# A transformer layer on one core: order of the first tiles' projections, place and stages of the expert weights' loads

### Which function is being tuned?

```python
x = x + attention(layernorm(x)); x = x + ffn(layernorm(x))

# attention: 16 heads, query head of 64 (nope) + 64 (rotary)
q = (h @ Wqa) @ Wqb                     # 192 -> 16 * 128
c_kv, k_pe = split(h @ Wkva)            # 64 + 64
q_pe, k_pe = rope(q_pe), rope(k_pe)
k_nope, v = split(c_kv @ Wkvb)          # per head 64 + 128
scores = causal(q_full @ k_full.T * scale)
out = (softmax(scores) @ v) @ Wo

# ffn: logits over 16 experts, the two best of the softmax as weights
y = sum_top2(w_e * (silu(g_e) * u_e) @ w_down[e])      # inner size 176
y = y + (silu(g_s) * u_s) @ shared_down                # inner size 352
```

### Which lines change?

The diff does the following:

- Tiles 0 and 1 are both projected in full ahead of section 0. Each gets a rotary buffer of its own, cut from its own buffer of `qT` (`early_pe`); `pe` serves the tiles from 2 on. In the first section the projections of tile 2 come earlier (`START`).
- The splits of the query weights go by use: the latent part first, then the rotary half (columns from NQ/2), then the other half; before, they went by rows. TensorE waits for each part just ahead of its use. The maxima of the shared weights are taken before those of the query weights; the output weights' maxima and the scales of the other weights, and the splits that use them, come later.
- The raw shared down weights lie in `oT`'s memory, no longer in `ga`. ScalarE's queue, not SyncE's, issues the four expert loads: the first half of wgu ahead of tile 0's copies, the second half in section 0, and wd at its end. Each half of wgu has a semaphore of its own, and the 16 search pieces wait only for what they read and are spread anew over sections 0 to 3.
- In the first section of each batch the turn of the norm of x (`turn_x`) is left out; it is issued in the next section, behind the output's turn, and `load_x` comes behind both.

```diff
@@ -87,14 +87,20 @@
...
               "rope_sum": (1, 2), "rope_hi": (1, 3), "half": (1, 3), "half_hi": (2, 0), "rope_lo": (2, 0), "down": (2, 0)}
+START = {**FIRST_TILE, "pe0": (0, 0), "pe1": (0, 1), "lat": (0, 2)}
 SIDE = [FIRST_TILE, SECOND, MIDDLE, MIDDLE, LONG, LONG, LONG, LONG]
+
+
+def places_in(t):
+
+    return START if t == 0 else SIDE[t % TB]
...
         return False
-    return (k, sub) == (None, None) if not has(t) else SIDE[t % TB][name] == (k, sub)
+    return (k, sub) == (None, None) if not has(t) else places_in(t)[name] == (k, sub)
...
@@ -103,7 +109,7 @@
...
                                                 ("gate", t - 2), ("up", t - 2), ("out", t - 1), ("down", t - 2)) if has(tile)]
-        order += sorted(jobs, key=lambda job: SIDE[t % TB][job[0]]) if has(t) else jobs
+        order += sorted(jobs, key=lambda job: places_in(t)[job[0]]) if has(t) else jobs
     return {job: k for k, job in enumerate(order)}
...
@@ -245,6 +251,7 @@
...
+        w_gu = [sem(f"gate_up_in{k}") for k in range(KD)]
         xin = [sem(f"x_in{k}") for k in range(XS)]
...
@@ -270,24 +277,24 @@
...
         r_wvT, at = cut(ga, at, H, C)
-        r_wsd, at = cut(ga, at, 3, D)
         r_wo, at = cut(gb, 0, H, D)
...
         r_wr, at = cut(gb, at, KD, E)
+        r_wsd, _ = cut(oT[:, :, :, :].rearrange("p a k n -> p (a k n)").bitcast(F32), 0, 3, D)
         r_wq = work[:, 0:KD * (NQ + 2 * C)].rearrange("p (k n) -> p k n", k=KD)
...
         SPLITS = [
-            *((r_wq[:, k, 0:NQ], wq[:, 0, k, 0:NQ], wq[:, 1, k, 0:NQ], P, A_Q) for k in range(KD)),
             (r_wq[:, :, NQ:], wq[:, 0, :, NQ:], wq[:, 1, :, NQ:], P, A_KV),
+            *((r_wq[:, :, a:a + NQ // 2], wq[:, 0, :, a:a + NQ // 2], wq[:, 1, :, a:a + NQ // 2], P, A_Q) for a in (NQ // 2, 0)),
             (r_out, wout[:, 0], wout[:, 1], P, A_O),
...
         ]
-        FIRST = KD + 1
+        FIRST = 3
         wgu_v = wgu.rearrange("e (k p) j -> p k e j", k=KD)
...
@@ -343,6 +350,13 @@
...
+        early_pe = [qT[:, k, :, :].rearrange("p a n -> p (a n)").bitcast(F32)[:, 0:NPE].rearrange("p (h r) -> p h r", r=ROPE)
+                    for k in range(2)]
+
+        def pe_of(n):
+
+            return early_pe[n] if n < 2 else pe
+
         def own_wait(eng):
...
@@ -440,13 +454,15 @@
...
                 i = t % TB if has(t) else None
-                if has(m + 1):
-                    load_x(m + 1)
                 if has(q) and i == 0:
...
                     turn_output(p, 1)
+                if has(m - 1) and i == 1:
+                    turn_x(m - 1)
+                if has(m + 1):
+                    load_x(m + 1)
                 if has(q) and i not in (0, 1):
...
@@ -456,7 +472,7 @@
...
                     turn_x2(p)
-                if has(m):
+                if has(m) and i != 0:
                     turn_x(m)
...
@@ -478,14 +494,11 @@
...
             turn_x(2)
-            turn_keys(0)
-            turn_queries(0)
-            section(-1)
-            sp.wait_ge(s.lo_made, len(SPLITS))
-            for k in range(KD):
-                load(gu_raw[:, k], wgu_v[:, k], s.w_gu)
-            for k in range(2):
-                load(d_raw[0:KE, k], wd_v[:, k], s.w_d)
+            for n in range(2):
+                turn_keys(n)
+                turn_queries(n)
+            load_x(4)
+            turn_x(3)
             for t in range(NT + 2):
...
@@ -789,16 +802,21 @@
...
             pe_.wait_ge(s.c_ready, 1)
-            pe_.wait_ge(s.lo_made, FIRST)
+            pe_.wait_ge(s.lo_made, 1)
             pe_.wait_ge(s.wo_copied, H // 2)
-            side(-2)
-            latent(1)
-            project(1, "pe0", H * NOPE, 512)
-            project(1, "pe1", H * NOPE + 512, 512)
-            first_scores(0)
-            project(1, "q0", 0, 512)
-            project(1, "q1", 512, 512)
+            for n in range(2):
+                latent(n)
+                if n == 0:
+                    pe_.wait_ge(s.lo_made, 2)
+                project(n, "pe0", H * NOPE, 512)
+                project(n, "pe1", H * NOPE + 512, 512)
+                if n == 0:
+                    pe_.wait_ge(s.lo_made, FIRST)
+                project(n, "q0", 0, 512)
+                if n == 1:
+                    first_scores(0)
+                project(n, "q1", 512, 512)
             for t in range(NT + 2):
...
@@ -937,21 +955,21 @@
...
                 act.wait_ge(s.side_made, JOB["lat", n] + 1)
-                if n > 0:
+                if n > 1:
...
                     act.wait_ge(s.ckv_ready, n - KS + 1)
-                copy(pe[:, H, :], f_ps[:, C:2 * C])
+                copy(pe_of(n)[:, H, :], f_ps[:, C:2 * C])
                 copy(ks_sb[:, n % KS, 0, 0:C], f_ps[:, 0:C]).then_inc(s.hi_q, 1)
...
                 act.wait_ge(s.side_made, JOB[f"pe{g}", n] + 1)
-                if n > 0 and g == 0:
+                if n > 1 and g == 0:
                     act.wait_ge(s.rope_done, n)
-                copy(pe[:, 8 * g:8 * g + 8, :], f_ps.rearrange("p (h r) -> p h r", r=ROPE)).then_inc(s.side_free, 1)
+                copy(pe_of(n)[:, 8 * g:8 * g + 8, :], f_ps.rearrange("p (h r) -> p h r", r=ROPE)).then_inc(s.side_free, 1)
...
@@ -963,8 +981,8 @@
...
                 act.wait_ge(s.rot_s, 3 * n + 2)
-                copy(ks_sb[:, n % KS, 0, C:HD], pe[:, H, :])
-                copy(qs[:, 0, :, NOPE:HD], pe[:, 0:H, :]).then_inc(s.rot_s, 1)
+                copy(ks_sb[:, n % KS, 0, C:HD], pe_of(n)[:, H, :])
+                copy(qs[:, 0, :, NOPE:HD], pe_of(n)[:, 0:H, :]).then_inc(s.rot_s, 1)
...
@@ -1055,27 +1073,31 @@
...
                     side(t, k, 3)
+                    if (t, k) == (0, 0):
+                        load(gu_raw[:, 1], wgu_v[:, 1], w_gu[1])
                 side(t, units(t), 0)
+                if t == 0:
+
+                    act.wait_ge(s.lo_made, len(SPLITS))
+                    for k in range(2):
+                        load(d_raw[0:KE, k], wd_v[:, k], s.w_d)
             out_weights(4, H // 2)
-            latent_copies(0)
-            rope_copy(0, 0)
-            rope_copy(0, 1)
-            query_hi(0, 0)
-            query_hi(0, 1)
-
-            act.wait_ge(s.scales, 2)
-            hi_parts(SPLITS[FIRST:FIRST + 2])
-            rope_hi(0)
-            latent_copies(1)
-            rope_copy(1, 0)
-            rope_copy(1, 1)
-            hi_parts(SPLITS[FIRST + 2:])
+
+            load(gu_raw[:, 0], wgu_v[:, 0], w_gu[0])
+            for n in range(2):
+                latent_copies(n)
+                rope_copy(n, 0)
+                rope_copy(n, 1)
+                query_hi(n, 0)
+                if n == 0:
+                    query_hi(n, 1)
+                rope_hi(n)
             exps(0, 0, 0)
             exps(0, 0, 1)
-            query_hi(1, 0)
             query_hi(1, 1)
-            rope_hi(1)
+            act.wait_ge(s.scales, 2)
+            hi_parts(SPLITS[FIRST:])
             for t in range(NT):
...
@@ -1193,6 +1215,8 @@
...
                 largest(amax_kv[:, :], r_wq[:, :, NQ:])
+                for raw, col in ((r_wsg, A_SG), (r_wsd, A_SD), (r_wr, A_R)):
+                    largest(amax[:, col:col + 1], raw.rearrange("p k n -> p (k n)"))
                 for n in range(8):
...
@@ -1208,9 +1232,7 @@
...
-            def other_weights():
-                for raw, col in ((r_wsg, A_SG), (r_wsd, A_SD), (r_wr, A_R)):
-                    largest(amax[:, col:col + 1], raw.rearrange("p k n -> p (k n)"))
+            def out_magnitudes():
                 for n in range(8):
...
@@ -1218,6 +1240,7 @@
...
+            def other_scales():
                 dve.wait_ge(s.amax_reduced, 2)
...
@@ -1228,14 +1251,17 @@
...
-                dve.wait_ge(s.w_gu, 16 * KD)
-                dve.wait_ge(s.w_d, 16 * 2)
+                half = KD * E // E4
+                dve.wait_ge(w_gu[0], 16)
+                if last > half // KD:
+                    dve.wait_ge(w_gu[1], 16)
+                if last > half:
+                    dve.wait_ge(s.w_d, 16 * 2)
                 for n in range(first, last):
...
                     link(ins)
-                    half = KD * E // E4
                     largest(amax[:, A_GU:A_GU + 1], amax_e[:, 0:half])
...
@@ -1268,14 +1294,15 @@
...
                 dve.wait_ge(s.rope_s, 6 * n + 6)
-                dve.tensor_tensor(pe, pe, rope_cos(n), ALU.mult).then_inc(s.rot_s, 1)
+                pe_n = pe_of(n)
+                dve.tensor_tensor(pe_n, pe_n, rope_cos(n), ALU.mult).then_inc(s.rot_s, 1)
                 dve.wait_ge(s.rot_s, 3 * n + 1)
-                dve.tensor_tensor(pe, pe, rot2, ALU.add).then_inc(s.rot_s, 1)
+                dve.tensor_tensor(pe_n, pe_n, rot2, ALU.add).then_inc(s.rot_s, 1)
...
                 dve.wait_ge(s.rot_s, 3 * n + 3)
-                dve.tensor_tensor(ks_sb[:, n % KS, 1, C:HD], pe[:, H, :], ks_sb[:, n % KS, 0, C:HD], ALU.subtract)
-                dve.tensor_tensor(qs[:, 1, :, NOPE:HD], pe[:, 0:H, :], qs[:, 0, :, NOPE:HD], ALU.subtract).then_inc(s.rope_done, 1)
```

(42 more changed lines are left out.)

### What does the profiler show before the change?

The page is one execution under the profiler, slowest core; times in us unless marked ns, Lnnn a source line. Parts: engine busy times, 40 slices in busy tenths (PEclk is TensorE's granted clock), DMA queues, the critical chain, the costliest instruction groups (busy, mean ns, idle before and its releaser), DMA issues.

```text
span 1898.7 us, 45991 instructions
## 1 busy us (share of the span) xinstructions
PE 1554.0 (82%) x16418; PEld 1103.5 (58%) x16419; DVE 1312.9 (69%) x2964; ACT 1030.9 (54%) x2344; POOL 980.7 (52%) x1580
## 2 busy tenths in 40 slices
PE   8545788999868999998699999968999996389980
PEld 3123556766646666666467766655766674256660
DVE  1445886787758877887587787867877885245556
ACT  1323555666545666666476666655666663256660
POOL 3023666656457776644686665646676224134440
PEclk9767898999989999999899999998999998699995
DMA  5056431222234432113533323143541201633327
GB/s 160 0 143 138 74 72 44 46 54 54 53 68 90 87 60 54 35 34 61 96 77 65 60 56 58 31 89 59 91 68 37 47 15 41 157 110 105 100 77 266
DMA packets 333653, 143.96 MB, mean 76 GB/s; under 512 B 277168, under 2 KB 328403, under 8 KB 333398
## 3 DMA queue, kind: packets, MB, share of 16 engines
q1 hardware_dynamic: 318550, 117.33, 30.2%
q0 software_dynamic: 6912, 16.83, 2.7%
q10 hardware_dynamic: 8000, 7.23, 1.3%
HBM read 46.78 MB, written 29.53 MB: 40 GB/s over the span
## 4 chain that ended last, share of the span: by engine, by line
PE 50%; DVE 22%; issue 8%; ACT 7%; DMA 6%; POOL 5%; SPq 3%; DVEq 1%; ACTq 0%; POOLq 0%
PE of_ps L590 23%; PE s_ps L590 15%; PE t_ps L746 10%; DVE pT L1458 6%; DVE smax L1429 3%; ACT pT L899 2%; DVE smax L1433 2%; DMA wd_sb<-wd 2%; DVE nmax L1440 1%; DMA oT<-os_ 1%; POOL xn L576 1%; DVE nmax L1437 1%; ACT probs L1023 1%; DVE smax L1411 1%; ACT work L899 1%
## 5 line engine op out<-in xcount | busy, mean ns | idle before, releaser
L1458 DVE TENSOR_TENSOR pT<-t_ps,pT 128x512 f16<-128x512 f32 (+3 forms) x688 | 409.7, 598 | 183.0 <-ACT pT L899 170.4
L899 ACT CAST pT<-t_ps 128x512 f16<-128x512 f32 (+3 forms) x688 | 355.1, 516 | 312.4 <-PE t_ps L746 312.3
L590 PE MATMUL s_ps<-kT,qT 128*128 128x512 f16 (+3 forms) x2304 | 494.6, 329 | 18.2 <-DMA qT<-work 13.9
L746 PE MATMUL t_ps<-id,probs 128*128 128x128 f32 x2304 | 384.4, 282 | 90.1 <-DVE pT L1458 46.2
L746 PEld LDWEIGHTS t_ps<-id,probs 128*128 128x128 f32 x2304 | 258.6, 142 | 190.4 <-issue 103.4
L1023 ACT ACTIVATE probs<-s_ps,nmax,fac 128x640 f32<-128x640 f32 (+3 forms) x256 | 269.3, 1052 | 1.7 <-DVE nmax L1437 1.6
L590 PEld LDWEIGHTS s_ps<-kT,qT 128*128 128x128 f16 x2304 | 218.8, 99 | 87.6 <-DMA qT<-work 14.8
L590 PEld LDWEIGHTS of_ps<-ckv,pT 128*128 128x128 f16 x6912 | 243.2, 98 | 43.2 <-DVE o_sb L1292 10.5
L590 PE MATMUL of_ps<-ckv,pT 128*128 128x64 f16 x6912 | 259.9, 194 | 8.1 <-DVE o_sb L1292 7.8
L590 PE MATMUL of_ps<-weights,xT 128*128 128x512 f16 (+1 forms) x960 | 215.3, 363 | 60.7 <-DVE ks_sb L1254 37.0
L590 PEld LDWEIGHTS of_ps<-weights,xT 128*128 128x128 f16 x960 | 83.2, 102 | 147.3 <-DVE ks_sb L1254 40.5
(11 more groups left out here) (202 smaller groups left out, 2468.0 us busy)
## 6 DMA issues: line engine op xcount, KB each, us to landing
work<-lists SPq DMA_DIRECT2D x80, 128.5 KB
wgu_sb<-wgu SPq DMA_DIRECT2D x2, 2816.0 KB, 14.5
x_sb<-x SPq DMA_DIRECT2D x32, 128.0 KB
x<-x SPq DMA_DIRECT2D x32, 128.0 KB
dense<-den SPq DMA_DIRECT2D x32, 128.0 KB
weights<-dense SPq DMA_DIRECT2D x1, 4096.0 KB, 16.7
qT<-y_exp SPq DMA_DIRECT2D x16, 256.0 KB, 5.4
work<-y_exp SPq DMA_DIRECT2D x16, 256.0 KB, 7.0
```

The costliest lines, as they stand in the source:

```text
L590: return pe_.matmul(o, a, b, start=start, stop=stop)
L746: last = pe_.transpose(t_ps[:, h, c * P:(c + 1) * P], probs[:, u % 2, g * L + j * P:g * L + (j + 1) * P], id32[:, :])
L899: return act.copy(o, i)
L1458: dve.tensor_tensor(pT[:, u % 2, 1, h, 0:w], t_ps[:, h, 0:w], pT[:, u % 2, 0, h, 0:w], ALU.subtract).then_inc(s.lo_p, 1)
```

### How fast was the old version?

| quantity | value |
|---|---|
| time, median of 3 runs | 1887.88 us (1882.58 to 1888.48) |
| profiled execution: time, span | 1900.6 us, 1898.7 us |
| busy PE / DVE / ACT / POOL | 82% / 69% / 54% / 52% of the span |
| mean granted TensorE clock | 0.931 |
| chain that ended last | PE 50%, DVE 22%, issue 8%, ACT 7%, DMA 6%, POOL 5%, SPq 3% |

### What was predicted before the run?

The prediction took a chain of short steps, not any engine, to limit the first 180 us. Removing 21 + 19 = 40 us and giving back 8 left 32 us net: 1856 us, range 1842 to 1872.

### Faster or slower?

Faster: a run takes 1.7% less time than it did.

The changed kernel takes 1853.43 us (median of 4 runs, 1850.47 to 1855.93) against 1885.9 us before (median of 4 runs): a ratio of 0.9828 with a 95% interval of 0.9803 to 0.9853, or 32.5 us less. The profiled execution of the kernel before took 1900.6 us, some 15 us over its median, so the spans of the two profiles lie 45.6 us apart, 13 us more than the medians.

What follows compares the result with a forecast made beforehand.

Steps and rivals of the forecast that it cites:

- 8 given back: First 180 us: ScalarE's issue of four loads, 1.6 us each, and leftover splits, some 7 us of VectorE, cost 8 us.
- The later norm turn has slack: SyncE's queue in each batch's first section: issuing the turn of x later costs nothing; no gain was counted.
- a possible loss of 3 us for each batch: Slower case: the later norm turn costs 3 us at each of four batches, 12 us; ending slower had chance 0.03.
- TensorE's hole of 21 us is nearly all gone: TensorE's 20.98 us idle behind VectorE's first magnitude search nearly vanishes, as no search waits for all four loads: 21 us.
- a way to end slower: ScalarE held 14.97 us by load issue, transposes colliding with loads for 11.84 us: 27 us lost together; slower had chance 0.03.
- The queries of tile 1 about 19 us earlier: Ahead of section 0: tile 1's queries turned at about 105 rather than 123.94; 19 us, containing the pe projection's 9.
- The pe projection of tile 0: TensorE's projection, waiting for VectorE until 75.74, can start near 66 once splits and magnitudes move: 9 us.
- The searches only move between units: VectorE's search pieces, sections 0 to 3: their new places shift work between units; no gain or loss was counted.

### Why the time was forecast rightly, and the way to it not

The forecast was 1856 us and faster; the kernel takes 1853.43 us. The sum behind it had the wrong terms: two errors cancelled, and that the number came out is luck. It held that the start, all that happens ahead of and in the first section, would give 32 us (21 from loads of the expert weights that no search waits for any more, 19 from the new order of the first tiles, less 8 given back), that the later turn of x would give nothing, and the searches' places nothing. The start gave 9 us, the turn 14 and the places 7.3.

**Where the gain really lies.** The main cause, with nearly half of the gain, is the order in SyncE's queue. (A turn is a DMA transpose that SyncE issues.) Before, in the first section of each later batch the turn of x waited for GpSimd's norm while the turn of the finished outputs stood behind it. The turn of x waited 1.2 to 1.8 us and took 1.19 us itself, and the output's transpose, right behind it, took 5.1 to 5.6 us to land, against 3.3 to 3.5 us once the turn of x had gone behind it; that the traffic of the turn and load of x causes this second part is read from the traces, not tested. Moving the turn of x (and its load) behind the output's, alone, brought the kernel before from 1884.34 to 1870.38 us (14 us); undoing it in the changed kernel cost 18.6 us. From there the rest adds up in steps: the loads in stages on ScalarE's queue and searches that wait only for their half, to 1869.73 us (nothing beyond the intervals), the search pieces in their new places to 1862.4 us (7.3 us), and the new start, with own rotary buffers and splits by use, to 1853.43 us (9 us). That is 31 us of the 32.5. The kernels were timed on different occasions; as ratios to the kernel before, timed each time beside them, the steps read 0.9931, 0.9922, 0.9884 and 0.9828, each within about 0.003.

**"The later norm turn has slack" was wrong.** It was even counted as a possible loss of 3 us for each batch. What has slack is the turn of x, which is needed two sections later; what has none is the output's turn that it blocked. In the profile of before the second tile of a batch takes 42.1 us, with the turn moved alone 35.7 to 37.7 us. The chain of before had the evidence in plain sight: the norm's pieces on GpSimd until 549.35 us, the turn of x at 549.37, the output's turn at 552.25, its transpose, then the output projection. The prediction read the first 215 us alone, and judged the move by the entry that was moved and not by the entries behind it in the queue.

**"TensorE's hole of 21 us is nearly all gone" was wrong in what it was worth.** The hole did close, from 20.98 to 4.33 us. But with the turn of x moved in both, the kernel before takes 1870.38 us with its hole of 21.14 us, and 1869.73 us once its loads are issued in stages and each search waits only for its half: the hole is 4.33 us, tile 0 ends 17 us earlier, and tile 1 ends at 208.3 us in both. Which queue issues the loads matters no more: with them back on SyncE's queue, ahead of the first section, the changed kernel takes 1851.98 us, the same (its hole is 4.33 us too, as its searches wait only for their half). The loads' bytes have to pass in either case. In the changed kernel they pass beside the turns: the turn of tile 2's queries holds SyncE's queue for 19.81 us, where one without such traffic takes 4.8 us. TensorE waits 6.40 us, behind a ScalarE that stands still 12.47 us for the first turn of tile 0's output to land, and 7.15 us for the second, which the queries' turn holds up. With the two wd loads moved into section 1 the queries' turn took 4.86 us, tile 1 ended 18.3 us earlier, and the kernel took 1846.19 us; the next turn of queries then took 10.98 us. So the hole is worth something once nothing collides, though the intervals of the two times, 7 us apart, overlap. The prediction named this collision as a way to end slower and left it out of the sum. Of the 8 us that it did give back, the four loads' issue took 2.5 us of ScalarE's queue, and the leftover splits 5 us of VectorE; the term that was missing is the traffic of wd beside the turns.

The DMA traffic between 137 and 163 us of the changed kernel, by queue (q10 is ScalarE's, q1 SyncE's; the share is of all 16 engines' time):

```profile
q10 hardware_dynamic: 2838, 2.88, 56.6%
q1 hardware_dynamic: 4460, 1.13, 52.2%
```

Both queues took about half of the same 16 engines. The Trainium skill, page "DMA: Bandwidth & Descriptors", section "Issuing engines are not separate DMA queues", says that DMAs of ScalarE, SyncE and GpSimd end up on the same 16 engines and interleave, so that issuing from several of them saves only the issue time. By that rule a move to ScalarE's queue frees the issuing queue and nothing else; the changed kernel with the loads back on SyncE's queue, 1851.98 against 1853.43 us, agrees.

**"The queries of tile 1 about 19 us earlier" was too large.** They are turned at 110.87 us instead of 123.94: 13.1 us. The pe projection of tile 0 came near its forecast, 68.22 instead of 75.74 us, a gain of 7.5 where 9 were forecast. Most of the rest went into a wait that the new order makes on GpSimd, whose timeline shows it:

```profile
88.52 0.39 POOL L1761 PARTITION_ALL_REDUCE amax_all<-amax  x1 [10.21 <-DVEq L1241]
96.02 3.23 POOL L1664 TENSOR_TENSOR work<-qT,sin_sb 128x544 f32<-128x544 f32 x2 [7.12 <-issue]
```

The reduction over partitions for the other weights now stands between the rotations of tiles 0 and 1, and 7.12 us pass behind it before GpSimd starts on tile 1. ScalarE's copy of the pe projection had been ready at 92.02 us (91.44 + 0.58), so 4.0 us of it were lost, and VectorE stood idle for 11.02 us until 99.34. With the start of before, that reduction ran at 73.45 us, 8.6 us ahead of the first rotation. Whether moving it would bring 4 us was not tried. In the end the start was worth 9 us.

**"The searches only move between units" was wrong.** Where they stand matters: with the start of before and all else as changed, the kernel takes 1862.4 us with the pieces in their new places and 1869.73 us in the old ones. In the old places four pieces of wd stood in a row, 4.58 us in one stretch of VectorE, and from 232 to 260 us TensorE was busy for 22.2 us against 27.1. That the row is the cause is read from the rows, not tested by itself.

So 32 us were forecast from the start alone. There were 9 from the start and about none from the loads; the missing 21 to 23 us came from the two parts that I had called neutral, 14 from the turn and 7.3 from the searches.

### What carries over to other kernels?

When an entry moves in an in-order queue, price the entries behind it: an early entry that waits for a slow producer charges its wait and its issue to everything behind it, here once in each of three batches. When a wait for a large load goes away, ask in the same trace what the same bytes will run beside, and count the collision in the sum; a hole that closes on one engine is a gain only if a mark some tiles later has moved too. Try optional work on a busy engine in single pieces between units before a row of them at a section's end: new places were worth 7.3 us here.

### What the hardware did that was not expected

- DMA transposes beside a large load stretch strongly: the turn of queries, 4.8 us of SyncE's queue, became 19.81 us beside 2816 KB of wd, while 2816 KB of wgu on idle queues landed in 10.3 and 11.5 us.
- GpSimd stood still for 7.12 us behind a reduction over partitions of 0.39 us, with nothing in the profile that it waited for. Behind the later reduction, that for the expert weights, the gap is 6.73 to 7.50 us in all eight traces, and ahead of it 5.87 to 6.82 us.
- A load of 2816 KB cost ScalarE's queue 0.38 and 0.37 us of issue when nothing else was in flight on it (at 62.41 and 123.81 us). The prediction had 1.6 us each, from SyncE's rows, where two such loads behind a transpose took 3.21 us.
